# Softmax probabilities of the second attention layer: high parts on ScalarE, low parts on VectorE

## The chip, the cores and the metric

The kernel runs on the 8 cores of one Trainium2 chip. Two cores share one of four sequences: both hold the whole sequence of 512 tokens, and each computes the outputs of 256 of them. No data passes between cores. The metric is the device time of the slowest core, in microseconds (us).

## The reference

Two blocks follow each other. In each, `x` is normalised, goes through causal attention and through a feed-forward network, and the two are combined as `x + attention * silu(ffn)`. The first block has 16 heads of 16 and 4-bit weights in its network; the second, where the change lies, has 16 heads of 128 and a mixture of 16 experts.

```python
def _L1_attn_ref(query, w_q, b_q, w_k, b_k, w_v, b_v, w_o, b_o):
    q = (query @ w_q + b_q).reshape(B_, T_, NUM_HEADS, HEAD_SIZE)
    k = (query @ w_k + b_k).reshape(B_, T_, NUM_HEADS, HEAD_SIZE)
    v = (query @ w_v + b_v).reshape(B_, T_, NUM_HEADS, HEAD_SIZE)
    logits = jnp.einsum('bthd,bThd->bhtT', q, k) * jax.lax.rsqrt(jnp.float32(HEAD_SIZE))
    ...
    weights = jax.nn.softmax(logits, axis=-1)
    attn = jnp.einsum('bhtT,bThd->bthd', weights, v).reshape(B_, T_, NUM_HEADS * HEAD_SIZE)
    out = attn @ w_o + b_o
    return out
```

## The kernel before

Products keep nearly float32 accuracy by splitting each factor in two float16 parts: the high part is the rounded value, the low part is what is left. `split_product` (line 79) multiplies high by high, high by low and low by high, three matmuls for one product. So each intermediate result is copied out twice: once as high part (mostly ScalarE) and once as the difference (mostly VectorE or GpSimd).

`attention1` (line 1243) is the second layer's attention. It goes through the 16 heads in a software pipeline written out by hand, in one loop over the step `n` on each engine. In step `n`, TensorE projects the keys and queries of head `n + 3`, makes the scores of head `n + 2`, the weighted values of head `n`, the value projection of head `n + 1`, and the output product of head `n - 1`. Every engine runs its own list in order; semaphores tie the lists together. What depends on a head alternates between two buffers (`n % 2`).

A core has 256 rows of queries, in two strips of 128. Because of the causal mask one strip needs 512 keys and the other 256, so a head's probabilities are 128 x 768 (`PCOL`, `KEYS`, `FILLS`). They go through these steps:

- `maxima` (L1590, VectorE): scores from PSUM are scaled and masked into `ex`, and the row's extreme goes to `nbias`.
- `softmax_exp` (L1515, ScalarE): the exponential in place in `ex`, with the row sum in `rsum`.
- `probs` (VectorE): the reciprocal `rinv` of the row sums (L1598), then for each strip the scaling of `ex` in place (L1603, float32) and the cast to float16 into `pn` (L1604), the high part. `do` makes VectorE wait for its own last result.
- `probs_lo` (L1343, GpSimd): `ex` minus the high part, both strips in one operation of 128 x 768, into the low half of `pn`.
- `turn` (L1363): the queue of SyncE issues one transposing DMA for both parts, from `pn` to `pt`.
- `weighted` (TensorE): values times `pt`. Its result gets a high part in `at` on ScalarE (L1543) and a low part on VectorE, `output_lo` (L1608).

Keys, queries and values get their high parts on ScalarE in `high` (L1503, L1508) and their low parts on VectorE in `low` (L1574, L1578).

Beside this, weights for the later work stream in as pieces (`Pieces`, line 1156): SyncE's queue loads one (L1210, behind the transpose of the same step), ScalarE makes its high part (L1215, at the end of its step) and GpSimd its low part (L1224, behind the probabilities of the same step). The first 16 pieces fall in this stage, one in each step: ten of 128 x 1024, then four of 128 x 1600 and two of 128 x 1536. From step 2 on VectorE also carries one small part of the experts' router in each step (`route`).

The order of ScalarE's step is: key high, query high, two exponentials, output high, value high, piece. VectorE's is: key low, first maximum, query low, second maximum, router, probabilities, output low, value low.

Of the kernel before, what the change touches and what calls it, by code (L numbers as in the profile page):

```python
# [13 lines left out]
ALU = mybir.AluOpType  # L14
ACT = mybir.ActivationFunctionType
# [1227 lines left out]
def attention1(nc, A, xT, xo, mine, ident, ident_b, zeros, wqk, wv, wo, bqkv, experts, pieces, psum):  # L1243
# [4 lines left out]
    NI = H1  # L1248
    KEYS = [BLOCK * (j + 1) for j in range(NO)]
# [6 lines left out]
    with ExitStack() as c:  # L1256
# [45 lines left out]
        s_mm, biased, exp_done = sem("s_mm"), sem("bias_ready"), sem("exp_done")  # L1302
        pn_hi, pn_lo = sem("pn_hi"), sem("pn_lo")
        p_turned = [sem(f"p_turned{par}") for par in range(2)]
# [9 lines left out]
        def pieces_at(n):  # L1314
            return [n + 2] if 0 <= n + 2 < pieces.early else []

        with nc.Block() as block:
            @block.gpsimd
            def _(pool):
# [20 lines left out]

                def probs_lo(n):
                    pool.wait_ge(pn_hi, 2 * n + 2)
                    pool.tensor_tensor(pn[:, n % 2, 1, :], ex[:, n % 2, :], pn[:, n % 2, 0, :],  # L1343
                                       ALU.subtract).then_inc(pn_lo, 1)

                for n in range(-2, NI):
                    if n + 2 < NI:
                        probs_lo(n + 2)
                    for i in pieces_at(n):
                        pieces.low(pool, i)  # L1350

            @block.sync
            def _(sp):
# [3 lines left out]
                def turn(n):  # L1357

                    sp.wait_ge(pn_lo, n + 1)
                    if n >= 2:  # L1360
                        sp.wait_ge(av_mm, n - 1)
                        sp.wait_ge(p_turned[n % 2], 16 * (n // 2))
                    sp.dma_start_transpose(pt[:, n % 2, :, :, :].rearrange("p a b q -> p (a b) q"),  # L1363
                                           pn[:, n % 2, :, :].rearrange("p a k -> p (a k)")).then_inc(p_turned[n % 2], 16)
# [131 lines left out]
            def _(act):  # L1496
# [13 lines left out]
                def softmax_exp(n, f):  # L1510
# [5 lines left out]
                                   accum_out=rsum[:, n % 2, i:i + 1]).then_inc(exp_done, 1)  # L1516

                act.activation(idle[:, :], zeros[:, 0:1], ACT.Exp)
                for n in range(-3, NI):
# [24 lines left out]
                    if 0 <= n + 1 < NI:  # L1544
                        high(n + 1, 2)
                    for i in pieces_at(n):
                        pieces.high(act, i)

            @block.vector
            def _(dve):  # L1550
                step = Count(chain)

                def do(ins):
                    step(ins)
                    step.wait(dve)
# [25 lines left out]
                def maxima(n, f):  # L1581
# [5 lines left out]
                    if f == 0 and n >= 2:  # L1587
                        dve.wait_ge(exp_done, n * 2 - 2)
                        dve.wait_ge(pn_lo, n - 1)
                    dve.tensor_tensor_reduce(out=ex[:, n % 2, PCOL[i]:PCOL[i] + w], in0=SB[f][:, 0:w],  # L1590
# [3 lines left out]

                def probs(n):

                    dve.wait_ge(exp_done, n * 2 + 2)
                    do(dve.reciprocal(rinv[:, n % 2, :], rsum[:, n % 2, :]))  # L1598
                    if n >= 2:
                        dve.wait_ge(p_turned[n % 2], 16 * (n // 2))  # L1600
                    for i in FILLS:
                        s = slice(PCOL[i], PCOL[i] + KEYS[i])
                        do(dve.tensor_scalar(ex[:, n % 2, s], ex[:, n % 2, s], rinv[:, n % 2, i:i + 1], None, ALU.mult))  # L1603
                        dve.tensor_copy(pn[:, n % 2, 0, s], ex[:, n % 2, s]).then_inc(pn_hi, 1)  # L1604

# [79 lines left out]
                for n in range(-3, NI):  # L1685
# [19 lines left out]
                    if 0 <= n + 2 < NI:  # L1705
                        probs(n + 2)
                    if 0 <= n < NI:
                        output_lo(n)
                    if 0 <= n + 1 < NI:
                        low(n + 1, 2)  # L1710


# [217 lines left out]
```

## Time and profile before

| what | us |
|---|---|
| median of 3 runs (347.99 to 351.26) | 350.2 |
| the profiled execution's own time | 348.39 |
| its span, slowest core (core 0) | 346.6 |
| spans of the 8 cores | 339.4 to 346.6 |
| core 0: TensorE busy, share of the span | 301.7, 87% |
| VectorE busy | 276.7, 80% |
| ScalarE busy | 199.8, 58% |
| GpSimd busy | 180.2, 52% |

The span runs from the first to the last instruction of a core. The rows below are of this one execution, of core 0 where no other core is named. PE is TensorE, DVE VectorE, ACT ScalarE, POOL GpSimd, SPq the DMA queue of SyncE. A row of the timeline gives the start and the duration in microseconds; the brackets behind it give the idle time of the engine ahead of the instruction and what ended it.

### The profile page before, as it was taken

The numbers are of one execution on the slowest core, as the hardware profiler recorded it, in microseconds if no ns is written. First come the engines' busy times: TensorE is split into PE (matmuls) and PEld (weight loads), VectorE is DVE, ScalarE is ACT, GpSimd is POOL, SyncE is SP. The second block draws the span as 40 slices with busy tenths as digits, with TensorE's granted clock in tenths as the row PEclk, the third lists the DMA queues.
The fourth block names the chain that finished last, engine by engine and source line by source line (L and its number), as shares of the span: only waits on it lengthen the run. The fifth ranks groups of instructions, "written<-read, shape, count | busy, mean of one in ns | idle before, by whom it ended". The sixth has DMA issues, their size and how long they took to land. (4 is left out here: it accounts for less than half of the span.)

```text
span 346.6 us, 6920 instructions; the slowest of 8 cores (339.4 to 346.6 us)
## 1 busy us (share of the span) xinstructions
PE 301.7 (87%) x2565; PEld 199.2 (57%) x2565; DVE 276.7 (80%) x637; ACT 199.8 (58%) x354; POOL 180.2 (52%) x119
## 2 busy tenths in 40 slices
PE   6894929999899978999996899999999777988993
PEld 2341304555444644556554677877777665877882
DVE  5979894799998867678778678889999936789764
ACT  4536734456627665855567477787877615444431
POOL 8646303447544745672236745747678654566100
PEclk9996765899969999999999899999999999999998
DMA  7583496000000301230046856576988790650000
GB/s 170 130 185 108 142 220 174 11 4 1 2 1 0 123 4 61 73 115 0 2 117 122 222 127 168 121 153 191 184 219 170 168 221 16 191 182 17 2 0 30
DMA packets 41157, 35.95 MB, mean 104 GB/s; under 512 B 27938, under 2 KB 35620, under 8 KB 41124
## 3 DMA queue, kind: packets, MB, share of 16 engines
q1 hardware_dynamic: 41124, 35.51, 41.3%
q8 instruction: 20, 0.33, 0.4%
q14 instruction: 13, 0.11, 0.1%
HBM read 27.94 MB, written 1.25 MB: 84 GB/s over the span
## 5 line engine op out<-in xcount | busy, mean ns | idle before, releaser
L566 POOL TENSOR_TENSOR b_pT<-b_ex,b_pT 128x1280 f16<-128x1280 f32 x16 | 42.1, 2633 | 26.6 <-ACT b_pT L407 26.6
L86 PE MATMUL bank<-s_xT,b_wffn 128*128 128x512 f16 x192 | 53.6, 424 | 2.5 <-DVE b_g L1071 2.5
L1224 POOL TENSOR_TENSOR s_w<-s_stage_pieces,s_w 128x1600 f16<-128x1600 f32 (+2 forms) x13 | 39.7, 3052 | 15.1 <-ACT s_w L1215 14.6
L1343 POOL TENSOR_TENSOR a_pn<-a_ex,a_pn 128x768 f16<-128x768 f32 x16 | 26.3, 1643 | 31.7 <-DVE a_pn L1604 19.8
L889 ACT ACTIVATE b_ex<-bank 128x512 f32<-128x512 f32 (+1 forms) x48 | 21.8, 526 | 36.0 <-PE bank L630 36.0
L395 POOL TENSOR_TENSOR b_hT<-b_gp,b_hT 128x512 f16<-128x512 f32 x15 | 20.5, 1365 | 37.7 <-ACT b_hT L895 37.7
L86 PE MATMUL bank<-s_xo,s_w 128*128 128x256 f16 x300 | 35.2, 273 | 0.5 <-DVE m_gb L1833 0.5
L86 PEld LDWEIGHTS bank<-s_xT,b_wffn 128*128 128x128 f16 x192 | 18.4, 105 | 24.7 <-issue 7.1
L86 PEld LDWEIGHTS bank<-s_xo,s_w 128*128 128x128 f16 x300 | 29.2, 98 | 4.3 <-DVE m_gb L1833 0.8
L961 DVE CUSTOM_DVE_ANT_0 b_masked<-bank,b_causal 128x512 bf16<-128x512 f32 (+1 forms) x64 | 27.4, 485 | 3.7 <-PE bank L598 3.7
L86 PE MATMUL bank<-b_wdown,b_hT 128*128 128x256 f16 x192 | 24.1, 276 | 2.6 <-POOL b_hT L395 2.4
L86 PE MATMUL bank<-a_pt,a_vv 128*128 128x256 f16 (+1 forms) x192 | 18.4, 246 | 8.0 <-DMA a_pt<-a_pn 4.6
L86 PE MATMUL bank<-s_wv,s_xT 128*128 128x128 f16 x384 | 25.3, 225 | 0.0
L86 PE MATMUL bank<-s_xT,s_wqk 128*128 128x512 f16 x96 | 23.8, 385 | 1.6 <-DVE a_kk L1574 0.8
L1515 ACT ACTIVATE a_ex<-a_ex,a_nbias 128x512 f32<-128x512 f32 (+1 forms) x32 | 19.6, 614 | 9.2 <-DVE a_nbias L1590 8.5
L86 PEld LDWEIGHTS bank<-s_wv,s_xT 128*128 128x128 f16 x384 | 23.3, 101 | 0.2
L1215 ACT ACTIVATE s_w<-s_stage_pieces 128x1600 f16<-128x1600 f32 (+2 forms) x13 | 18.6, 1428 | 6.8 <-DMA s_stage_pieces<-in_w 6.8
L86 PE MATMUL bank<-s_w,m_hT 128*128 128x256 f16 x150 | 18.4, 273 | 4.5 <-DVE m_hT L1827 4.4
L86 PEld LDWEIGHTS bank<-a_pt,a_vv 128*128 128x128 f16 x192 | 15.7, 98 | 10.6 <-issue 5.5
L86 PEld LDWEIGHTS bank<-b_wdown,b_hT 128*128 128x128 f16 x192 | 17.7, 99 | 5.9 <-POOL b_hT L395 3.5
L598 PE MATMUL bank<-b_ks,b_qs 48*128 48x512 f16 (+1 forms) x64 | 13.7, 328 | 8.2 <-DVE b_nm L961 6.2
L86 PEld LDWEIGHTS bank<-s_w,m_hT 128*128 128x128 f16 x150 | 14.3, 98 | 7.2 <-DVE m_hT L1827 5.6
(228 smaller groups left out, 691.4 us busy)
## 6 DMA issues: line engine op xcount, KB each, us to landing
s_stage_pieces<-in_w SPq DMA_DIRECT2D x8, 800.0 KB, 4.7
fp_codes<-in_codes SPq DMA_DIRECT2D x6, 512.0 KB, 9.7
s_stage_pieces<-in_w SPq DMA_DIRECT2D x4, 768.0 KB, 4.6
b_stage<-in_wqk SPq DMA_DIRECT2D x4, 512.0 KB, 3.9
s_stage_pieces<-in_wo SPq DMA_DIRECT2D x4, 512.0 KB, 3.9
s_stage_pieces<-in_wqk SPq DMA_DIRECT2D x4, 512.0 KB, 4.4
fp_scale_hi<-scale_rows_hi SPq DMA_DIRECT2D x6, 256.0 KB
fp_scale_lo<-scale_rows_lo SPq DMA_DIRECT2D x6, 256.0 KB
```

The source lines that it names most:

```text
L86: mm = pe.matmul(out, lhs[c][a], rhs[c][b], start=start and c == 0 and i == 0, stop=stop and c == n - 1 and i == 2, skip_group_check=True)
L395: eng.tensor_tensor(hT[:, s % 2, 1, :], gp[:, :], hT[:, s % 2, 0, :], ALU.subtract).then_inc(h_lo, 1)
L566: pool.tensor_tensor(pT[:, h % 2, 1, :], ex[:, h % 2, :], pT[:, h % 2, 0, :], ALU.subtract).then_inc(p_lo, 1)
L598: mm = pe.matmul(X[b][:, col:col + w], q[:, i * P:(i + 1) * P], k[:, 0:w], start=True, stop=True, skip_group_check=True)
L889: act.activation(ex[:, h % 2, c0:c1], X[b][:, 0:c1 - c0], ACT.Exp).then_inc(exp_done, 1)
L961: ins = dve.tensor_tensor_reduce(out=masked[:, b * T + col:b * T + col + w], in0=X[b][:, col:col + w], in1=causal[:, T - w:T], scale=-1.0, ...
L1215: act.activation(hi, full, ACT.Copy).then_inc(self.hi_done, 1)
L1224: eng.tensor_tensor(lo, full, hi, ALU.subtract).then_inc(self.lo_done, 1)
L1343: pool.tensor_tensor(pn[:, n % 2, 1, :], ex[:, n % 2, :], pn[:, n % 2, 0, :], ALU.subtract).then_inc(pn_lo, 1)
L1515: act.activation(s, s, ACT.Exp, bias=nbias[:, n % 2, i:i + 1], scale=-1.0, accum_out=rsum[:, n % 2, i:i + 1]).then_inc(exp_done, 1)
```

## The change

GpSimd's `probs_lo` goes. `probs` is split in three: VectorE keeps the reciprocal (`inverse`), ScalarE makes the high parts straight from the unscaled exponentials, with the reciprocal as the scale of a copy (`probs_high`), and VectorE makes each strip's low part in one operation, exponential times reciprocal minus high part (`probs_lo`). `ex` is no longer overwritten. `pn_lo` now counts twice for a head. ScalarE's two copies stand between the value's high part and the weight piece; VectorE's two operations stand at the end of its step, behind the value's low part, and each waits for its high part.

```diff
--- before.py
+++ after.py
@@ -1300,7 +1300,7 @@
 
         p_mm, p_hi, p_lo = ([sem(f"{n}_{e}") for n in "qkv"] for e in ("mm", "hi", "lo"))
         s_mm, biased, exp_done = sem("s_mm"), sem("bias_ready"), sem("exp_done")
-        pn_hi, pn_lo = sem("pn_hi"), sem("pn_lo")
+        rinv_done, pn_hi, pn_lo = sem("rinv_done"), sem("pn_hi"), sem("pn_lo")
         p_turned = [sem(f"p_turned{par}") for par in range(2)]
         av_mm, ao_hi, ao_lo, wo_mm = sem("av_mm"), sem("ao_hi"), sem("ao_lo"), sem("wo_mm")
         others = sem("others_loaded")
@@ -1338,14 +1338,7 @@
                 pool.tensor_tensor(wg[:, 1], wg32[:, :, :], wg[:, 0], ALU.subtract).then_inc(g_lo, 1)
                 pool.tensor_tensor(bo[:, 1, :], bost, bo[:, 0, :], ALU.subtract).then_inc(g_lo, 1)
 
-                def probs_lo(n):
-                    pool.wait_ge(pn_hi, 2 * n + 2)
-                    pool.tensor_tensor(pn[:, n % 2, 1, :], ex[:, n % 2, :], pn[:, n % 2, 0, :],
-                                       ALU.subtract).then_inc(pn_lo, 1)
-
                 for n in range(-2, NI):
-                    if n + 2 < NI:
-                        probs_lo(n + 2)
                     for i in pieces_at(n):
                         pieces.low(pool, i)
 
@@ -1356,7 +1349,7 @@
 
                 def turn(n):
 
-                    sp.wait_ge(pn_lo, n + 1)
+                    sp.wait_ge(pn_lo, 2 * n + 2)
                     if n >= 2:
                         sp.wait_ge(av_mm, n - 1)
                         sp.wait_ge(p_turned[n % 2], 16 * (n // 2))
@@ -1514,6 +1507,15 @@
                     s = ex[:, n % 2, PCOL[i]:PCOL[i] + w]
                     act.activation(s, s, ACT.Exp, bias=nbias[:, n % 2, i:i + 1], scale=-1.0,
                                    accum_out=rsum[:, n % 2, i:i + 1]).then_inc(exp_done, 1)
+
+                def probs_high(n):
+                    act.wait_ge(rinv_done, n + 1)
+                    if n >= 2:
+                        act.wait_ge(p_turned[n % 2], 16 * (n // 2))
+                    for i in FILLS:
+                        s = slice(PCOL[i], PCOL[i] + KEYS[i])
+                        act.activation(pn[:, n % 2, 0, s], ex[:, n % 2, s], ACT.Copy,
+                                       scale=rinv[:, n % 2, i:i + 1]).then_inc(pn_hi, 1)
 
                 act.activation(idle[:, :], zeros[:, 0:1], ACT.Exp)
                 for n in range(-3, NI):
@@ -1543,6 +1545,8 @@
                         act.activation(at[:, n % 2, 0, :], AO[:, 0:OWN], ACT.Identity, bias=bv[:, n:n + 1]).then_inc(ao_hi, 1)
                     if 0 <= n + 1 < NI:
                         high(n + 1, 2)
+                    if 0 <= n + 2 < NI:
+                        probs_high(n + 2)
                     for i in pieces_at(n):
                         pieces.high(act, i)
 
@@ -1586,22 +1590,23 @@
                         dve.wait_ge(mask_done, 1)
                     if f == 0 and n >= 2:
                         dve.wait_ge(exp_done, n * 2 - 2)
-                        dve.wait_ge(pn_lo, n - 1)
+                        dve.wait_ge(pn_lo, 2 * n - 2)
                     dve.tensor_tensor_reduce(out=ex[:, n % 2, PCOL[i]:PCOL[i] + w], in0=SB[f][:, 0:w],
                                              in1=unseen.rearrange("p a k -> p (a k)")[:, 2 * BLOCK - w:2 * BLOCK],
                                              scale=-SC, scalar=-MASKED, op0=ALU.add, op1=ALU.min,
                                              accum_out=nbias[:, n % 2, i:i + 1]).then_inc(biased, 1)
 
-                def probs(n):
-
+                def inverse(n):
                     dve.wait_ge(exp_done, n * 2 + 2)
-                    do(dve.reciprocal(rinv[:, n % 2, :], rsum[:, n % 2, :]))
-                    if n >= 2:
-                        dve.wait_ge(p_turned[n % 2], 16 * (n // 2))
-                    for i in FILLS:
+                    dve.reciprocal(rinv[:, n % 2, :], rsum[:, n % 2, :]).then_inc(rinv_done, 1)
+
+                def probs_lo(n):
+                    for f, i in enumerate(FILLS):
                         s = slice(PCOL[i], PCOL[i] + KEYS[i])
-                        do(dve.tensor_scalar(ex[:, n % 2, s], ex[:, n % 2, s], rinv[:, n % 2, i:i + 1], None, ALU.mult))
-                        dve.tensor_copy(pn[:, n % 2, 0, s], ex[:, n % 2, s]).then_inc(pn_hi, 1)
+                        dve.wait_ge(pn_hi, 2 * n + f + 1)
+                        dve.scalar_tensor_tensor(out=pn[:, n % 2, 1, s], in0=ex[:, n % 2, s],
+                                                 scalar=rinv[:, n % 2, i:i + 1], in1=pn[:, n % 2, 0, s],
+                                                 op0=ALU.mult, op1=ALU.subtract).then_inc(pn_lo, 1)
 
                 def output_lo(n):
                     dve.wait_ge(ao_hi, n + 1)
@@ -1703,11 +1708,13 @@
                     if ROUTE_STEP <= n < ROUTE_STEP + ROUTE_PARTS:
                         route(n - ROUTE_STEP)
                     if 0 <= n + 2 < NI:
-                        probs(n + 2)
+                        inverse(n + 2)
                     if 0 <= n < NI:
                         output_lo(n)
                     if 0 <= n + 1 < NI:
                         low(n + 1, 2)
+                    if 0 <= n + 2 < NI:
+                        probs_lo(n + 2)
 
 
 def mixture(nc, A, x, xT, xo, x_own, mine, zeros, experts, pieces, stored, psum):
```

ScalarE, in the step that makes the probabilities of head 3, before. Names: `a_kk`, `a_qq`, `a_vv` keys, queries and values, `a_at` the attention output, `s_wqk` a weight piece.

```order
L1515 ACTIVATE a_ex,a_rsum<-a_ex,a_nbias 128x512 [waits a_bias_ready]
L1515 ACTIVATE a_ex,a_rsum<-a_ex,a_nbias 128x256 [waits a_bias_ready]
L1543 ACTIVATE a_at<-bank,s_bv 128x256 [waits a_av_mm]
L1508 ACTIVATE a_vv<-bank 128x512 [waits a_av_mm,a_v_mm]
L1215 ACTIVATE s_wqk<-s_stage_pieces 128x1024 [waits piece_loaded1]
L1503 ACTIVATE a_kk<-bank,s_bk 128x512 [waits a_s_mm,a_k_mm]
```

And with the change:

```order
L1508 ACTIVATE a_ex,a_rsum<-a_ex,a_nbias 128x512 [waits a_bias_ready]
L1508 ACTIVATE a_ex,a_rsum<-a_ex,a_nbias 128x256 [waits a_bias_ready]
L1545 ACTIVATE a_at<-bank,s_bv 128x256 [waits a_av_mm]
L1501 ACTIVATE a_vv<-bank 128x512 [waits a_av_mm,a_v_mm]
L1517 ACTIVATE a_pn<-a_ex,a_rinv 128x512 [waits a_p_turned1,a_rinv_done]
L1517 ACTIVATE a_pn<-a_ex,a_rinv 128x256
L1215 ACTIVATE s_wqk<-s_stage_pieces 128x1024 [waits piece_loaded1]
L1496 ACTIVATE a_kk<-bank,s_bk 128x512 [waits a_s_mm,a_k_mm]
```

Two instructions stand between the value's high part and the piece; the first waits for the reciprocal and for an earlier transpose. Everything behind them, first the piece and the next head's key high part, now stands behind that wait as well.

VectorE, in the same step, from the reciprocal on, before (`bank` is PSUM):

```order
L1598 RECIPROCAL a_rinv<-a_rsum 128x2 [waits a_exp_done]
L1603 TENSOR_SCALAR a_ex<-a_ex,a_rinv 128x512 [waits a_p_turned1,a_chain]
L1604 CAST a_pn<-a_ex 128x512 [waits a_chain]
L1603 TENSOR_SCALAR a_ex<-a_ex,a_rinv 128x256
L1604 CAST a_pn<-a_ex 128x256 [waits a_chain]
L1608 SCALAR_TENSOR_TENSOR a_at<-bank,s_bv,a_at 128x256 [waits a_ao_hi]
L1578 TENSOR_TENSOR a_vv<-bank,a_vv 128x512 [waits a_v_hi]
L1574 SCALAR_TENSOR_TENSOR a_kk<-bank,s_bk,a_kk 128x512 [waits a_k_hi]
L1590 ISA a_ex,a_nbias<-bank,a_unseen 128x512 [waits a_pn_lo,a_exp_done,a_s_mm]
```

And with the change:

```order
L1601 RECIPROCAL a_rinv<-a_rsum 128x2 [waits a_exp_done]
L1613 SCALAR_TENSOR_TENSOR a_at<-bank,s_bv,a_at 128x256 [waits a_ao_hi]
L1582 TENSOR_TENSOR a_vv<-bank,a_vv 128x512 [waits a_v_hi]
L1607 SCALAR_TENSOR_TENSOR a_pn<-a_ex,a_rinv,a_pn 128x512 [waits a_pn_hi]
L1607 SCALAR_TENSOR_TENSOR a_pn<-a_ex,a_rinv,a_pn 128x256 [waits a_pn_hi]
L1578 SCALAR_TENSOR_TENSOR a_kk<-bank,s_bk,a_kk 128x512 [waits a_k_hi]
L1594 ISA a_ex,a_nbias<-bank,a_unseen 128x512 [waits a_pn_lo,a_exp_done,a_s_mm]
```

The output's and the value's low parts moved up directly behind the reciprocal. The two operations on the probabilities stand between the value's low part and the next head's key low part.

## Rows read from the trace of the kernel before

**Rows 1.** Cores: span, then mean granted TensorE clock.
```profile
core 0: 346.6 us, clock 0.941
core 4: 343.8 us, clock 0.945
```

**Rows 2.** Windows: busy PE, PEld, DVE, ACT, POOL; then PEclk, DMA share, GB/s.
```profile
224.00:230.00 6.00, 6.00 (x63) 4.69 (x62) 5.34 (x17) 4.58 (x10) 3.83 (x3) 1.00 0.64 153
```

**Rows 3.** Timeline, one step: start us, us, engine, line, what, xcount [idle before].
```profile
222.28 0.69 ACT L1503 ACTIVATE a_kk<-bank,s_bk 128x512 f16<-128x512 f32 x1 [0.41 <-PE bank L86]
223.00 0.75 DVE L1574 SCALAR_TENSOR_TENSOR a_kk<-bank,s_bk,a_kk 128x512 f16<-128x512 f32 x1 [0.21 <-ACT a_kk L1503]
223.67 0.68 DVE L1590 CUSTOM_DVE_ANT_0 a_ex<-bank,a_unseen 128x512 f32<-128x512 f32 x1
224.40 0.72 ACT L1515 ACTIVATE a_ex<-a_ex,a_nbias 128x512 f32<-128x512 f32 x1
225.78 0.46 ACT L1543 ACTIVATE a_at<-bank,s_bv 128x256 f16<-128x256 f32 x1
226.24 0.60 ACT L1508 ACTIVATE a_vv<-bank 128x512 f16<-128x512 f32 x1
226.73 1.05 ACT L1215 ACTIVATE s_wv<-s_stage_pieces 128x1024 f16<-128x1024 f32 x1
228.19 0.69 ACT L1503 ACTIVATE a_kk<-bank,s_bk 128x512 f16<-128x512 f32 x1 [0.41 <-PE bank L86]
```

**Rows 4.** Scaling copies on ScalarE (line query: duration ns min/median/max).
```profile
L1811 ACT ACTIVATE s_x_own<-s_x,s_mine x1: 710/710/710, 326.4 to 326.4; 128x512 f32<-128x512 f32 x1
```

**Rows 5.** Groups by line and shape, 176 to 290 us: busy us, mean ns.
```profile
L1343 POOL TENSOR_TENSOR a_pn<-a_ex,a_pn 128x768 f16<-128x768 f32 x16 | 26.3, 1643 | 31.7 <-DVE a_pn L1604 19.8 <-ACT s_wo L1215 4.3 <-ACT s_wv L1215 4.3
L1515 ACT ACTIVATE a_ex<-a_ex,a_nbias 128x256 f32<-128x256 f32 x16 | 8.1, 506 | 0.7 <-DVE a_nbias L1590 0.2
L1215 ACT ACTIVATE s_w<-s_stage_pieces 128x1600 f16<-128x1600 f32 x5 | 7.6, 1530 | 0.0
L1567 DVE SCALAR_TENSOR_TENSOR a_unseen<-a_sees,s_mine,a_unseen 128x256 bf16<-128x256 bf16 x1 | 0.5, 483 | 0.0
```

**Rows 6.** Timeline, start of the stage on core 0.
```profile
182.87 0.15 DVE L1598 RECIPROCAL a_rinv<-a_rsum 128x2 f32<-128x2 f32 x1
186.24 0.72 ACT L1515 ACTIVATE a_ex<-a_ex,a_nbias 128x512 f32<-128x512 f32 x1 [0.89 <-DVE a_nbias L1590]
186.69 1.56 SPq L1363 DMA_TRANSPOSE a_pt<-a_pn  x1
187.49 0.58 ACT L1508 ACTIVATE a_vv<-bank 128x512 f16<-128x512 f32 x1
187.96 1.04 ACT L1215 ACTIVATE s_wqk<-s_stage_pieces 128x1024 f16<-128x1024 f32 x1
188.91 0.68 ACT L1503 ACTIVATE a_kk<-bank,s_bk 128x512 f16<-128x512 f32 x1
192.24 1.15 PE L86 MATMUL bank<-a_pt,a_vv 128*128 128x256 f16 x12 [3.48 <-DMA a_pt<-a_pn]
```

**Rows 7.** The first values' product after that wait, core 0 and core 4.
```profile
193.22 2.72 PE L86 MATMUL bank<-s_wv,s_xT 128*128 128x128 f16 x24
192.92 1.50 PE L86 MATMUL bank<-s_wv,s_xT 128*128 128x128 f16 x24
```

**Rows 8.** Timeline, end of the stage on core 0.
```profile
265.95 3.23 POOL L1224 TENSOR_TENSOR s_w<-s_stage_pieces,s_w 128x1600 f16<-128x1600 f32 x1
267.18 2.03 DVE L1672 TENSOR_SCALAR a_rank<-a_rank 128x32 f32<-128x32 f32 x1
279.50 1.42 SPq L1363 DMA_TRANSPOSE a_pt<-a_pn  x1
284.41 1.15 PE L86 MATMUL bank<-a_pt,a_vv 128*128 128x256 f16 x12 [1.11 <-DMA a_pt<-a_pn]
```

**Rows 9.** Last stage: one VectorE operation with both inputs in SBUF (ns min/median/max).
```profile
L1827 DVE TENSOR_TENSOR m_hT<-m_gp,m_hT x13: 426/693/2777, 292.0 to 340.1; 128x512 f16<-128x512 f32 x12, 128x256 f16<-128x256 f32 x1
```


## The prediction

> **What bounds the kernel now.** First the cores: core 0 has the longest span, 346.6 us, the next-worst named here, core 4, 343.8 [rows 1]. The profiled execution took 348.39 us, so 1.8 us lie around the span; the sum below is made against it and then moved to the median of the runs shown, 350.2. Then the windows of the stretch that the diff touches, the second layer's attention (about 175 to 288 us on core 0): in its middle TensorE is busy 6.00 of 6.00 us at full clock, VectorE 5.34, ScalarE 4.58, GpSimd 3.83 [rows 2]. Then the timeline of one step: the keys' high part of one head starts on ScalarE at 222.28 and of the next at 228.19, so a step lasts 5.91 us, and both times ScalarE had waited 0.41 us for TensorE [rows 3]. TensorE paces the middle. It does not pace the ends: at the start it waits 3.48 us for the first turned probabilities [rows 6], and at the end 1.11 us for the last ones, behind a VectorE that waited for GpSimd on the way [rows 8].
>
> **The change, part by part.**
>
> GpSimd loses 16 operations of 1.64 us [rows 5], 26.3 us, none of them replaced there. In the middle GpSimd has room, so this alone is worth nothing there. At the start and the end it stood in a row: last cast, 1.64 us, transpose.
>
> VectorE loses the scaling and the cast of both strips and gets one operation for each strip. Its nearest rows are the operation of the same kind on 512 columns, 0.75 us [rows 3], and on 256 columns from SBUF, 0.48 us [rows 5]. VectorE stays inside its step. Its order also changes: the attention output's low part no longer stands behind the probabilities, but in the middle TensorE is never idle [rows 2], so no one there waits for it and nothing is gained.
>
> ScalarE gets two operations a step. The trace has a copy with a per-partition scale on 128x512 from SBUF, 0.710 us [rows 4]; for 256 columns the nearest is the exponential, 0.506 us [rows 5]. Operations that follow each other on ScalarE start about 0.1 us before the one ahead has ended (226.24 plus 0.60 is 226.84, the next starts at 226.73 [rows 3]), so the pair takes 0.61 + 0.40 = 1.01 us of the queue. Bounds: if the scale costs nothing over the plain 0.60 of row 226.24, 0.85 us; if nothing overlaps, 1.22 us.
>
> **Whether that hides.** By busy time it would: 4.58 + 1.0 is under 5.91. But ScalarE's queue is part of a ring with VectorE. Key high part (ScalarE) releases key low part (VectorE), behind it stands the masked maximum, that releases the exponentials (ScalarE), behind them stand output high, value high, now the new pair, the weight piece, and the next key high part. Start to start, from rows: key high to key low 0.72; to the maximum 0.67; to the first exponential 0.73 [rows 3]; two exponentials 1.25 (186.24 to 187.49 [rows 6], where nothing was awaited between them; 1.38 in the middle, 224.40 to 225.78, where the second one waited for its maximum); output high 0.36 (0.46 less the overlap); value high 0.49; weight piece 0.95 (1.05 less the overlap) [rows 3]. That is 5.17 before, I take 5.15, and TensorE's 5.91 covers it. With the pair it is 6.16, over 5.91: the ring takes over from TensorE, a step grows by 0.25 us, and TensorE idles that much. For the four steps that carry a 1600-column piece, 1.53 instead of 1.05 [rows 5], the ring is 6.64. The maximum's queue on VectorE has the new low parts ahead of it, but they end 0.95 us after the 256-column operation started on ScalarE and the next key low part is released 2.07 us after it, so they lie beside other work.
>
> **The walk on core 0.** Start: the reciprocal of head 0 ends at 183.02 [rows 6]; the pair runs from 183.05, the first weight piece follows at 184.06 and the third key high part at 185.01. Low parts: the first can start at 183.8, the two take 0.7 and 0.45, and I allow 0.2 for GpSimd's bias subtraction that runs at this point (an estimate), so the transpose is issued at 185.15 instead of 186.69 [rows 6], 1.5 earlier. It landed 5.5 us after issue, so TensorE resumes at 190.7 instead of 192.24. Ring: 185.01 + 0.72 + 0.66 + 0.72 gives the exponentials at 187.11, value high 188.36, pair 188.84, piece 189.85, fourth key high part 190.80, against 188.91 before [rows 6]: here the ring is 1.9 late. On core 0 that is under cover of the long wait and of the slow stretch behind it: the values' product took 2.72 us there and 1.50 on core 4 at full clock [rows 7].
>
> Middle: from the fourth key high part to the last one are eight steps with short pieces and four with long ones: 190.80 + 8 x 6.16 + 0.15 (an estimate for the router's tanh) + 4 x 6.64 = 266.8. Before, the last key high part stood at 263.8 (228.19 plus six steps of 5.91 and 0.2), so the ring is now 3.0 late.
>
> End: before, VectorE fell behind. The router's scaling of 32 columns took 2.03 us and ended at 269.21, 0.03 after GpSimd's 3.23 us operation [rows 8]: it waited for GpSimd. The scalings of the probabilities are operations of the same kind and open to the same wait; they leave with the change, the 32-column one stays. Walking on from 266.8: exponentials of head 14 at 268.9, its reciprocal at 271.3 (behind the 32-column one, which ends with GpSimd's 1600-column piece at about 270.2), pair to 272.36, four VectorE operations (2.1 us start to start) to 273.45, maximum and exponentials of head 15 at 274.2, output high 275.4, value high 275.8, pair from 276.3, low parts done 278.15. The transpose is issued at 278.2 instead of 279.50 and takes the same 4.9 us: TensorE's last weighted product at 283.1 instead of 284.41 [rows 8]. The last stage starts behind a barrier and moves as one piece.
>
> Sum on core 0: 283.1 - 284.4 = -1.3 us, made of about -1.5 to -2 at the start, +5 in the middle (partly taken up by core 0's own slow stretch), and the rest back at the end. Core 4 has no slow values' product (1.2 us less to win), so it gains about nothing and stays just under core 0's 345.3. I take -1.0: 347.4 for a profiled execution like this one, 349.2 against the median.
>
> **What speaks against the change.** A VectorE operation of the last stage that reads two SBUF tensors took 0.426 to 0.693 us alone and up to 2.78 beside GpSimd [rows 9]. The new low parts read two SBUF tensors. Here I expect no meeting: a piece on GpSimd now starts right behind its high part and ends 4.8 us after that high part began, and the next low parts start about 6.3 after it, 1.5 us of room.
> The Trainium skill, page "SBUF — State Buffer", section "Who interferes with whom", says that a VectorE instruction with two SBUF inputs contends with a GpSimd instruction that reads SBUF, the later one blocked for the whole of the earlier; rows 9 agree (2777 against 693 ns). By that rule a meeting is all or nothing, which is the third rival.
>
> **The rivals.**
> 1. TensorE still paces (the ring is shorter than I add up, under 5.91). For it: today's 0.41 us wait and ScalarE's 4.58 of 6. Against it: the ring's terms are start-to-start times from rows. Then the last key high part stays at 263.8, the end takes the same 16.3 us from it, the last product starts at 280.1: -4.3, and with the start's 1.5 it is -5.8, 344.4 us.
> 2. The ring is longer: the spacings of the middle hold (1.38 and 0.46 in place of 1.25 and 0.36), so 6.4 and 6.9. Fourteen steps of 0.25 more: +3.5 - 1.3 = +2.2, 352.4 us; with the pair at its upper 1.22 another 3, over 1% slower.
> 3. Slower through one mechanism: the new low parts meet GpSimd's 1600- and 1536-column pieces. Price up to 2.1 us (2.78 less 0.69) in each of six steps, less 1.1 us of slack: +6, 355 us. It decides once a piece's load lands over 1.5 us late, since that is the room.
> That the change fails to do what it says can be excluded by the order: GpSimd has none of these operations left.
>
> **How the numbers follow.** Forecast 0.60 (its own range 347.5 to 351.5), rival 1 0.14, rival 2 0.17, rival 3 0.09. Within 1% of 350.2, about what a measurement here can tell from no change, is 346.7 to 353.7. Faster: rival 1 and 0.03 of the forecast, 0.17. Slower: rival 3 and about half of rival 2, 0.17. Same: 0.66. The range leaves out rival 3 and half of rival 1: 345.0 to 354.0.
>
> **What would show it.** Right: ScalarE's key high parts 6.1 to 6.3 us apart with no wait for TensorE before them, 6.6 to 6.7 in the four long steps; TensorE with a short wait for a low part in every step; its first long wait near 1 us; copies with scale of 0.71 and 0.50 us; last transpose near 278 us of core 0's span. Wrong: steps of 5.91, or low parts of over 1 us beside GpSimd, or steps over 6.4.

## The result and the profile after

The changed kernel took 350.82 us, median of 20 runs (347.75 to 359.92), against 348.05 us of 20 runs of the kernel before beside it: ratio 1.0117, 95% interval 1.009 to 1.0144. It is slower by 1.2% (0.9 to 1.4). In a second measurement (experiment 5) the ratio was 1.0143, interval 1.0079 to 1.0208. The forecast was 349.2, 1.0 us under the kernel before, and "no difference". That 350.82 lies close to it is luck: the kernel before now has a median of 348.05 instead of 350.2.

In some executions, of either kernel, four cores or all run at a lower granted clock and the time is some per cent longer: medians here are of all runs, ratios and intervals leave such runs out, and in the profiles of experiments 1 to 4, where cores 0 to 3 have the lower clock, I read cores 4 to 7 unless all eight are named.

The profiled execution took 349.64 us. Its slowest core is core 2; rows of after are of core 2. The spans [rows 1 of before] are now:

```profile
core 0: 343.6 us, clock 0.953
core 2: 347.9 us, clock 0.948
core 6: 346.3 us, clock 0.953
```

The six microseconds of the middle with the same bounds as in [rows 2], in the windows view (busy PE, PEld, DVE, ACT, POOL, then clock, DMA share, GB/s):

```profile
224.00:230.00 6.00, 5.97 (x61) 4.51 (x60) 4.66 (x14) 4.94 (x12) 2.13 (x1) 1.00 0.65 153
```

The timeline of one step, to be laid beside [rows 3]:

```profile
226.46 0.68 ACT L1496 ACTIVATE a_kk<-bank,s_bk 128x512 f16<-128x512 f32 x1
227.17 0.75 DVE L1578 SCALAR_TENSOR_TENSOR a_kk<-bank,s_bk,a_kk 128x512 f16<-128x512 f32 x1 [0.77 <-ACT a_kk L1496]
227.84 0.68 DVE L1594 CUSTOM_DVE_ANT_0 a_ex<-bank,a_unseen 128x512 f32<-128x512 f32 x1
228.56 0.72 ACT L1508 ACTIVATE a_ex<-a_ex,a_nbias 128x512 f32<-128x512 f32 x1 [1.06 <-DVE a_nbias L1594]
229.80 0.45 ACT L1545 ACTIVATE a_at<-bank,s_bv 128x256 f16<-128x256 f32 x1
230.16 0.58 ACT L1501 ACTIVATE a_vv<-bank 128x512 f16<-128x512 f32 x1
230.64 1.11 ACT L1517 ACTIVATE a_pn<-a_ex,a_rinv 128x512 f16<-128x512 f32 x2
231.38 1.15 DVE L1607 SCALAR_TENSOR_TENSOR a_pn<-a_ex,a_rinv,a_pn 128x512 f16<-128x512 f32 x2
231.65 1.05 ACT L1215 ACTIVATE s_wo<-s_stage_pieces 128x1024 f16<-128x1024 f32 x1
232.60 0.67 ACT L1496 ACTIVATE a_kk<-bank,s_bk 128x512 f16<-128x512 f32 x1
```

From key high part to key high part it is 6.14 us. Before, both of them began behind a wait of 0.41 us for TensorE; now neither waits, and the only idle time of ScalarE in the step is 1.06 us ahead of the exponentials, for VectorE's maximum. That is the ring which was predicted, at the length predicted (6.16).

Groups by line and shape, which answer to [rows 4, 5]:

```profile
L1607 DVE SCALAR_TENSOR_TENSOR a_pn<-a_ex,a_rinv,a_pn 128x512 f16<-128x512 f32 x16 | 12.1, 757 | 0.8 <-ACT a_pn L1517 0.8
L1517 ACT ACTIVATE a_pn<-a_ex,a_rinv 128x512 f16<-128x512 f32 x16 | 11.5, 716 | 0.3 <-DVE a_rinv L1601 0.2
L1517 ACT ACTIVATE a_pn<-a_ex,a_rinv 128x256 f16<-128x256 f32 x16 | 8.0, 499 | 0.0
L1607 DVE SCALAR_TENSOR_TENSOR a_pn<-a_ex,a_rinv,a_pn 128x256 f16<-128x256 f32 x16 | 7.7, 479 | 0.0
```

The start of the stage, which answers to [rows 6], and then its end, which answers to [rows 8]:

```profile
183.82 1.56 SPq L1356 DMA_TRANSPOSE a_pt<-a_pn  x1
185.38 1.47 PE L86 MATMUL bank<-s_xT,s_wqk 128*128 128x512 f16 x6 [1.70 <-DVE a_kk L1578]
188.56 1.16 PE L86 MATMUL bank<-a_pt,a_vv 128*128 128x256 f16 x12
189.56 1.50 PE L86 MATMUL bank<-s_wv,s_xT 128*128 128x128 f16 x24
...
272.22 3.10 POOL L1224 TENSOR_TENSOR s_w<-s_stage_pieces,s_w 128x1536 f16<-128x1536 f32 x1 [3.56 <-ACT s_w L1215]
275.35 0.34 SPq L1210 DMA_DIRECT2D s_stage_pieces<-in_w  x1
276.30 1.87 SPq L1356 DMA_TRANSPOSE a_pt<-a_pn  x1
283.60 1.41 PE L86 MATMUL bank<-a_pt,a_vv 128*128 128x256 f16 x12 [3.71 <-DMA a_pt<-a_pn]
284.81 1.48 PE L86 MATMUL bank<-s_wo,a_at 128*128 128x256 f16 x6
286.09 2.29 PE L86 MATMUL bank<-s_xo,s_w 128*128 128x256 f16 x12
```

At the start the 3.48 us wait for the turned probabilities [rows 6] is gone, and with it the slow stretch: the values' product takes 1.50 us on all eight cores, where in the profile before it took 1.90 to 2.74 on five (0, 1, 5, 6, 7) and 1.50 on three.

At the end TensorE waits 3.71 us for the last transpose, where it waited 1.11 before. The transpose needed 7.30 us from its issue to TensorE's product. Cores begin this stage 3 to 6 us apart, so all times from here on count from a core's own first key high part (175.46 on core 2 after, 176.62 on core 0 before), written with a plus: the last transpose is issued at +100.84 here and was at +102.88 on core 0 before.

Three rows of core 0 before show what stood ahead of its last transpose (that of 279.50 [rows 8]), in the timeline:

```profile
273.32 3.10 POOL L1224 TENSOR_TENSOR s_w<-s_stage_pieces,s_w 128x1536 f16<-128x1536 f32 x1
276.45 0.34 SPq L1210 DMA_DIRECT2D s_stage_pieces<-in_w  x1
277.83 1.64 POOL L1343 TENSOR_TENSOR a_pn<-a_ex,a_pn 128x768 f16<-128x768 f32 x1 [1.41 <-DVE a_pn L1604]
```

In both kernels SyncE's queue issues the load of weight piece 16 (800 KB) ahead of the last transpose, as soon as GpSimd has done the low part of piece 14, whose buffer it fills (276.42, load at 276.45; after 275.32, load at 275.35). Before, GpSimd's own probabilities operation came next, and the transpose followed 3.05 us behind the load; now it follows 0.95 us behind. Means over the 8 cores:

| | before | after |
|---|---|---|
| key high part of head 3 | +12.29 | +14.18 |
| key high part of head 15 | +85.9 (84.5 to 87.2) | +89.7 |
| load of piece 16 issued | +98.53 | +99.88 |
| last transpose issued | +101.58 | +100.83 |
| from there to TensorE's product | 4.80 | 6.99 |
| last weighted product | +106.38 | +107.82 |
| start of the last stage (its first copy on ScalarE) | +110.45 | +112.72 |
| rest of the span | 57.60 | 57.88 |

So the transpose is 0.75 us earlier and the product that uses it 1.44 us later; of this the later issue of the load is 1.35. A further 0.83 us comes behind the wait: on four cores (2, 4, 5, 6) TensorE's three products of that place ran slower, on core 2 1.41, 1.48 and 2.29 us where core 0 before has 1.15, 0.82 and 1.47, and the last stage began 5.73 us behind the weighted product instead of 4.07. The windows view gives the granted clock there, after on core 2:

```profile
283.60:287.60 4.00, 4.00 (x26) 3.07 (x27) 0.48 (x1) 0.47 (x1) 0.00 (x0) 0.59 0.31 128
```

and before on core 0:

```profile
284.40:288.40 4.00, 3.77 (x36) 3.18 (x36) 0.48 (x1) 0.47 (x1) 0.00 (x0) 1.00 0.42 166
```

0.59 against 1.00: for most of these four microseconds TensorE had the lower of its two levels, 1.2 GHz instead of 2.4.

### The profile page after: what moved, and what is told of

It is laid out like the page before. It is cut to its first block and busy times, and to the rows that moved or that the text cites. A ratio compares the mean times of both kernels' runs of the same rounds, so it can differ in the third digit from the quotient of the medians.

```text
span 347.9 us, 6904 instructions; the slowest of 8 cores (340.9 to 347.9 us)
## 1 busy us (share of the span) xinstructions
PE 301.7 (87%) x2565; PEld 197.8 (57%) x2565; DVE 266.7 (77%) x605; ACT 212.0 (61%) x386; POOL 153.8 (44%) x103
## 5 line engine op out<-in xcount | busy, mean ns | idle before, releaser
L86 PE MATMUL bank<-s_xT,b_wffn 128*128 128x512 f16 x192 | 51.0, 408 | 3.8 <-DVE b_g L1071 3.8
L86 PE MATMUL bank<-s_xo,s_w 128*128 128x256 f16 x300 | 36.0, 276 | 0.5 <-DVE m_gb L1840 0.5
L86 PEld LDWEIGHTS bank<-s_xT,b_wffn 128*128 128x128 f16 x192 | 17.7, 102 | 24.7 <-DVE b_g L1071 4.8
L86 PE MATMUL bank<-s_wv,s_xT 128*128 128x128 f16 x384 | 24.1, 219 | 0.0
L1578 DVE SCALAR_TENSOR_TENSOR a_kk<-bank,s_bk,a_kk 128x512 f16<-128x512 f32 x16 | 12.0, 751 | 13.7 <-ACT a_kk L1496 13.7
L86 PEld LDWEIGHTS bank<-s_wv,s_xT 128*128 128x128 f16 x384 | 22.2, 98 | 0.2
L86 PE MATMUL bank<-a_kk,a_qq 128*128 128x512 f16 (+1 forms) x96 | 18.2, 326 | 1.0 <-DVE a_qq L1578 0.9
```

The source lines that it names most:

```text
L86: mm = pe.matmul(out, lhs[c][a], rhs[c][b], start=start and c == 0 and i == 0, stop=stop and c == n - 1 and i == 2, skip_group_check=True)
L1578: dve.scalar_tensor_tensor(out=dst[:, n % 2, 1, :], in0=(JB[1], KB(n))[j][:, 0:w], scalar=(bq, bk)[j][:, n:n + 1], in1=dst[:, n % 2, 0, :] ...
```

## Experiments

Times against the kernel before are of runs on the same chip. Experiments 1 to 4 ran together, 5 to 8 together and 9 to 11 together.

**Theory A**: the change loses because the load of piece 16 now stands close ahead of the last transpose. **Rivals**: the longer ring by itself, or a traffic that belongs to the changed kernel, costs the time.

**1. The changed kernel, last transpose ahead of the load.**

```diff
                     if 0 <= i - 2 < NI:
                         turn(i - 2)
-                    pieces.load(sp, i)
+                        if i - 2 == NI - 1:
+                            pieces.load(sp, i - 1)
+                    if i != NI:
+                        pieces.load(sp, i)
```

> The changed kernel with one reordering: SyncE's queue issues the last transpose ahead of the load of piece 16 (800 KB) instead of 0.95 us behind it. Theory A (the load slows the last transpose): it lands 4.4 to 5.5 us after issue instead of the 7.0 us mean over the cores, TensorE's last wait falls from 3.7 to about 1.5 us, its clock stays full behind it, and the time falls by 2 to 3.5 us, to about 1% below the changed kernel, ratio to before 1.000 to 1.005. Theory B (the longer ring in the middle is the whole loss and the slow landing is chance or other traffic): landing stays near 7 us, ratio stays 1.009 to 1.014.

Measured 345.99 us, ratio to the kernel before 0.9936 (0.9881 to 0.999). The transpose is issued where it was, +100.8, and needs 4.76 us in the mean of all cores (4.33 on cores 4 to 7) instead of 6.99. No weighted product takes over 1.15 us. Theory A holds: the loss of 1.2% is gone with one swap in the queue, and the ratio is under the 1.000 to 1.005 that was expected.

**2. The kernel before, same swap.**

> The kernel before with the same reordering. There the load went out 3.05 us ahead of the last transpose, which landed after 4.8 us in the mean. Theory A: little left to win, 0 to 0.5 us of landing, ratio 0.997 to 1.001; if the load had been slowing it fully, 4.8 would fall too, to 3.9 as the median of all transposes, at most 1 us. Theory B: no difference, 1.000.

Measured 349.72 us, ratio 0.9971 (0.9867 to 1.0075): the interval is too wide to decide. The transpose needed 4.18 us to the product on cores 4 to 7.

**3. The kernel before, load held back.** The load waits for VectorE's last cast, and so stands 1.72 us ahead of the transpose instead of 3.05.

```diff
+                    if i == NI:
+                        sp.wait_ge(pn_hi, 2 * NI)
                     pieces.load(sp, i)
```

> The kernel before with the load of piece 16 held back until VectorE's last cast, so that it goes out about 1.7 us ahead of the last transpose instead of 3.05. Nothing else is moved. Theory A: landing grows from 4.8 to about 6 to 6.5 us, TensorE's last wait grows by as much, and the time grows by 1 to 3 us, ratio 1.003 to 1.010 (more where the clock falls after the wait). Theory B: landing stays under 5.5 us, ratio 1.000.

Measured 349.96 us, ratio 0.9994 (0.9932 to 1.0056): the expected loss of 0.3 to 1.0% did not show, and the interval leaves room for its lower part only. But the transpose needed 6.12 us in the mean of all cores, 1.3 more than in the kernel before (6.54 on cores 4 to 7, where the kernel before has 4.93). The transpose acts as Theory A says; what it costs in time, this run leaves open.

**4. Experiment 1, with ScalarE's gap filled.** The high parts of pieces 2 to 9 move from the end of the step into ScalarE's idle time ahead of the exponentials (1.06 us above), out of the ring's way.

```diff
+                    if 0 <= n < 8:
+                        for i in pieces_at(n):
+                            pieces.high(act, i)
                     if 0 < n + 2 < NI:
                         softmax_exp(n + 2, 0)
...
                         probs_high(n + 2)
-                    for i in pieces_at(n):
-                        pieces.high(act, i)
+                    if not 0 <= n < 8:
+                        for i in pieces_at(n):
+                            pieces.high(act, i)
```

> The reordering of e1, and ScalarE makes the high parts of pieces 2 to 9 in the 1.06 us in which it waits for the maximum, ahead of the exponentials, instead of at the end of its step. Ring theory: the ring loses 0.95 us, 6.14 becomes about 5.2, so TensorE paces again and these eight steps take 5.91 us, with its wait for low parts gone; 1.8 to 2 us less than e1, ratio to before 0.994 to 1.000. Rival (ScalarE's queue as a whole, not the ring, is what is full): the steps stay at 6.1 and the time is that of e1.

Measured 346.96 us, ratio 0.9889 (0.9807 to 0.9972). Timeline of ScalarE, core 5:

```profile
228.39 0.68 ACT L1499 ACTIVATE a_kk<-bank,s_bk 128x512 f16<-128x512 f32 x1
229.94 0.47 ACT L1499 ACTIVATE a_qq<-bank,s_bq 128x256 f16<-128x256 f32 x1 [0.87 <-PE bank L86]
230.31 1.05 ACT L1215 ACTIVATE s_wo<-s_stage_pieces 128x1024 f16<-128x1024 f32 x1
231.26 0.71 ACT L1511 ACTIVATE a_ex<-a_ex,a_nbias 128x512 f32<-128x512 f32 x1
234.30 0.68 ACT L1499 ACTIVATE a_kk<-bank,s_bk 128x512 f16<-128x512 f32 x1
```

The step is 5.91 us again, with a wait for TensorE in it: TensorE paces, with the same work on ScalarE as in the change. Order, not the amount of work, made the 6.14. The last five of the eight changed steps are 5.91 us on each of cores 4 to 7. How much of the time this brings is not shown: the intervals of experiments 1 and 4 overlap. On core 5 the last transpose is 2.7 us earlier than in experiment 1 (+98.11 against +100.80).

**5. The change, unaltered, once more.**

> The changed kernel unchanged, on the same chip as the next three. Theory A: last landing 6 to 8 us, ratio to before about 1.012.

Measured 349.38 us, ratio 1.0143 (1.0079 to 1.0208). Again 0.95 us between load and transpose, 7.32 us to the product, and six cores with slow products behind it.

**6. Experiment 4, the long pieces in the gap too** (`0 <= n < 14`).

> As e4, with the long pieces' high parts (pieces 10 to 15) also made ahead of the exponentials. Ring alone would give 1.53 - 1.06 = 0.47 us more than 5.2, under TensorE's 5.91, so another 2.9 us less than e4 by kh15. But GpSimd's 3.23 us then start about 3.7 us after the key high part and run over the new low parts: by the third rival's mechanism (two SBUF inputs meet GpSimd) the 512-column low parts of these steps take 1 to 2.5 us instead of 0.757, and steps stay at 6.5 or longer. If they don't meet, low parts stay at 0.76 and steps are 5.91.

Measured 346.62 us, ratio 1.0018 (0.9983 to 1.0054), slower than 4, and than 7 beside which it ran. Timeline of GpSimd and VectorE, then ScalarE, core 6:

```profile
240.78 3.22 POOL L1224 TENSOR_TENSOR s_w<-s_stage_pieces,s_w 128x1600 f16<-128x1600 f32 x1 [4.46 <-ACT s_w L1215]
243.33 1.22 DVE L1614 SCALAR_TENSOR_TENSOR a_pn<-a_ex,a_rinv,a_pn 128x512 f16<-128x512 f32 x1
...
258.15 1.54 ACT L1215 ACTIVATE s_w<-s_stage_pieces 128x1600 f16<-128x1600 f32 x1 [1.06 <-DMA s_stage_pieces<-in_w]
...
265.74 3.10 POOL L1224 TENSOR_TENSOR s_w<-s_stage_pieces,s_w 128x1536 f16<-128x1536 f32 x1 [2.68 <-ACT s_w L1215]
265.92 2.95 DVE L1684 TENSOR_SCALAR a_rank<-a_rank 128x32 f32<-128x32 f32 x1
269.77 1.12 ACT L1520 ACTIVATE a_pn<-a_ex,a_rinv 128x512 f16<-128x512 f32 x2 [2.12 <-DVE a_rinv L1608]
```

Here is the meeting of the prediction's third rival. The low part of 512 columns took 1.22 us beside GpSimd's 1600 columns (757 ns alone), and the router's 32 columns took 2.95 us and ended at 268.87, 0.03 us behind GpSimd's operation; ScalarE stood 2.12 us behind them, and once 1.06 us behind a load that its new place asks for too early. The Trainium skill, page "SBUF — State Buffer", section "Who interferes with whom", says that in VectorE's 2-port modes, which a `tensor_scalar` can enter, whoever issues first keeps the shared port pair for its whole instruction and the other waits it out. By that rule the 32 columns should end right behind GpSimd's operation, and here they do.

**7. Experiment 4, with the long pieces in two halves.** One half's high part at the end of its step, the other in the next step's gap, GpSimd's low part in halves too. ScalarE's loop, in part:

```diff
+                    if n > 8:
+                        for i in pieces_at(n - 1):
+                            pieces.high_half(act, i, 1)
                     if 0 < n + 2 < NI:
                         softmax_exp(n + 2, 0)
...
                         probs_high(n + 2)
...
+                    if n >= 8:
+                        for i in pieces_at(n):
+                            pieces.high_half(act, i, 0)
```

> As e4, with each long piece cut in two halves on ScalarE and GpSimd: first half at the end of the step (0.86 us), second in the gap ahead of the next step's exponentials. Ring theory: 5.2 + 0.76 = 5.96 us a long step instead of 6.61, so 2.5 us less than e4 by the last key high part; GpSimd's halves (about 1.65 us each) end before the next low parts start, so those stay at 0.76 us. Ratio to before 0.983 to 0.992. Rival: loads of 800 KB land too late for the earlier use, and ScalarE waits for the DMA.

Measured 341.51 us, ratio 0.9897 (0.9847 to 0.9947): with 8 the lowest ratio but for experiment 4, and a narrower interval. One of its last two long steps, ScalarE on core 6:

```profile
249.85 0.68 ACT L1527 ACTIVATE a_kk<-bank,s_bk 128x512 f16<-128x512 f32 x1
250.82 0.47 ACT L1527 ACTIVATE a_qq<-bank,s_bq 128x256 f16<-128x256 f32 x1 [0.29 <-PE bank L86]
251.20 0.86 ACT L1228 ACTIVATE s_w<-s_stage_pieces 128x800 f16<-128x800 f32 x1
255.04 0.86 ACT L1228 ACTIVATE s_w<-s_stage_pieces 128x800 f16<-128x800 f32 x1
255.81 0.68 ACT L1527 ACTIVATE a_kk<-bank,s_bk 128x512 f16<-128x512 f32 x1
```

5.96 us instead of 6.62; the first two long steps take 6.14 and 6.25. The last transpose stands at +96.75 in the mean, and the last stage begins at +105.10 against +113.40 in experiment 5, run beside it: 8.3 us, and the times differ by 7.9.

**8. The same, with piece 1 in the gap as well.**

> As e7, with piece 1 in the gap as well, which brings the fourth key high part forward by 0.95 us (14.18 to 13.2 us after the first). TensorE waits for the first turned probabilities there anyhow, so at most 0.4 us less than e7.

Measured 341.87 us, ratio 0.99 (0.9858 to 0.9942): nothing more. The key high part of head 3 came at +13.23 instead of +14.18, but that of head 6 where it was in experiment 7 (31.2 to 32.8, there 30.7 to 32.3): TensorE paces from there.

**9. The kernel before, load directly ahead of the transpose.** As experiment 3, with the wait on GpSimd's probabilities operation (`sp.wait_ge(pn_lo, NI)`), so that 0.45 us remain.

> The kernel before, with the load of piece 16 held until the probabilities of head 15 are complete, so that it is issued directly ahead of the last transpose (some 0.4 us) instead of 3.05 us. Nothing of the change is in it. Theory A (the load just ahead of the transpose is what the changed kernel pays for): the last transpose needs 6.6 to 7.5 us from issue to TensorE's weighted product (4.80 in the mean before, 6.12 with 1.72 us between them, 6.99 in the changed kernel with 0.95), on some cores TensorE runs slower behind the wait, and the time is 0.5 to 1.5% above the kernel before. Rival (the long landing belongs to the changed kernel's other work): landing under 5.5 us and ratio within 0.3% of 1.

Measured 349.69 us, ratio 1.0103 (1.0065 to 1.0141). Timeline, core 2:

```profile
275.14 0.35 SPq L1210 DMA_DIRECT2D s_stage_pieces<-in_w  x1
275.59 2.03 SPq L1363 DMA_TRANSPOSE a_pt<-a_pn  x1
283.64 2.08 PE L86 MATMUL bank<-a_pt,a_vv 128*128 128x256 f16 x12 [4.70 <-DMA a_pt<-a_pn]
285.51 0.84 PE L86 MATMUL bank<-s_wo,a_at 128*128 128x256 f16 x3
```

Nothing of the change is in this kernel, and it shows a loss of the change's size: 7.13 us to the product, all eight cores with 5.4 to 5.7 us from there to the last stage instead of 4.07, and 1%. With experiment 1 this settles Theory A against the rival that the loss belongs to the changed kernel's other work: the place of the load brings the loss without the change, and takes it away with the change.

**10 and 11. Experiments 1 and 2 once more.**

> The changed kernel with the last transpose issued ahead of the load of piece 16, once more, on another occasion. Theory A: again 0.3 to 0.9% under the kernel before, landing 4.4 to 5.0 us in the mean, no weighted product of over 1.2 us. Rival (the gain of the first time was the chip's): ratio 1.00 to 1.015, as the changed kernel itself.

> The kernel before with the same reorder, once more. Theory A: its landing was 4.80 us with 3.05 us between load and transpose, so there is 0.2 to 0.5 us to win: ratio 0.997 to 1.001. Rival (the reorder helps any kernel as much): ratio 0.985 to 0.99, which would say that the changed kernel's loss does not lie there alone.

Measured 344.75 us, ratio 0.9982 (0.9961 to 1.0003), for the changed kernel with the swap, and 345.52 us, 0.9992 (0.9965 to 1.002), for the kernel before with it. The product follows 4.48 and 4.69 us behind the transpose. The gain of experiment 1 came back smaller, and its interval reaches past 1: with the swap the change is worth nothing that I can claim. The swap on the kernel before is worth nothing either, as it should: its 3.05 us had nearly been enough. Experiment 11 also shows this kernel without the slow stretch at the start of the stage, on all eight cores: its last transpose stands at +100.1 to +100.6, the change's in the profiles of after and experiments 5 and 10 at +100.8 to +101.0.

**What the landings show.** Landings read from the view of DMA issues, on core 2 after, first the load and then the transpose:

```profile
s_stage_pieces<-in_w SPq DMA_DIRECT2D x1, 800.0 KB, 6.8
a_pt<-a_pn SPq DMA_TRANSPOSE x1, 7.2
```

The load lands at 275.35 + 6.8 = 282.15, the transpose at 276.30 + 7.2 = 283.50, 1.35 us behind it. The same over all eight cores of each kernel, in means (us):

| kernel | load ahead by | load lands after | transpose lands behind the load | transpose to product | load to product |
|---|---|---|---|---|---|
| before | 3.05 | 5.31 | 2.4 (1.4 to 4.0) | 4.80 | 7.85 |
| experiment 3 | 1.72 | 6.30 | 1.40 | 6.12 | 7.84 |
| after | 0.94 | 6.46 | 1.33 | 6.99 | 7.93 |
| experiment 5 | 0.95 | 6.78 | 1.35 | 7.32 | 8.27 |
| experiment 9 | 0.45 | 5.95 | 1.49 | 7.13 | 7.58 |
| experiments 1, 10, 11 | load behind | | | 4.76, 4.48, 4.69 | |

With the load close ahead, the transpose comes out some 1.4 us behind the load (1.2 to 1.6 on all 32 cores of rows two to five), whenever it was issued, and the product in the mean 7.6 to 8.3 us behind the issue of the load. Without a load ahead it needs 4.5 to 4.8. On the kernel before, four cores (0, 2, 6, 7) had it at about 1.4 already, and on the four others the load had landed after 4.2 to 4.4 us, 2.9 to 4.0 ahead of the transpose. The Trainium skill, page "DMA: Bandwidth & Descriptors", section "Two DMAs through the same engine are not ordered", says that within one queue of one DMA engine descriptors start in order. By that rule a transpose that is issued earlier behind the same load gains nothing; the table agrees.

The packets show the order itself. Those of the load are of 6400 bytes (800 KB in 128 rows), those of the transpose are under 512. The view of DMA packets, on core 2 after, from 276.30 to 279.70 and from 279.80 to 283.20:

```profile
DMA packets 117, 0.75 MB, mean 220 GB/s; under 512 B 0, under 2 KB 0, under 8 KB 117
DMA packets 1620, 0.65 MB, mean 192 GB/s; under 512 B 1581, under 2 KB 1581, under 8 KB 1619
```

For 3.4 us behind its issue at 276.30 the transpose moved nothing; the load did. In experiment 10 it is the other way round. On core 5 the transpose is issued at 273.27 and the load at 274.76, and from 274.40 to 277.50 all packets but one are the transpose's:

```profile
DMA packets 1409, 0.38 MB, mean 122 GB/s; under 512 B 1408, under 2 KB 1408, under 8 KB 1408
```

Whether a load on another queue would hold the transpose as well, no run shows.

## Why the prediction was wrong

- **The ring, right.** 6.14 us for 6.16, and 6.62 for 6.64 in the long steps, on all cores; head 3's key high part at +14.18 (190.80 less 176.62 is +14.18), head 15's at +89.7 for the +90.2 forecast. The scaled copies took 716 and 499 ns for 710 and 506. Rival 1 (TensorE paces) and rival 2 (a longer ring) are out. Experiment 4 confirms the cause: the same ScalarE work outside the ring gives 5.91.
- **Low parts, right.** 757 and 479 ns, no meeting with GpSimd, so rival 3 is out for the change itself. Its mechanism is real: experiment 6 brought it about.
- **The start, right for the transpose, wrong for what TensorE waits for.** Transpose at +8.36 (before +10.07), 1.7 earlier for 1.5; the product 2.5 us earlier than on core 0 before. But the ring took it back at once, as the walk had it. The walk kept a wait of near 1 us for the turned probabilities and the slow stretch behind it as cover; measured is 1.70 us for a key's low part, no wait for the probabilities, and no slow stretch.
- **The last transpose's issue, right for core 0, too narrow for the kernel.** Forecast +101.58, measured +100.83; core 0 had +102.88. But I took the walk from core 0, whose stage had begun with TensorE's slow stretch. The cores without it had +100.1 to +100.6 before, and the change brings every core to +100.8 to +101.0: it has no slow stretch, but its longer ring costs the cores that had none before 0.2 to 0.7 us at this place. In the prediction this was one clause, on core 4 ("it gains about nothing").
- **The step that failed: the last transpose "takes the same 4.9 us".** It took 6.99 in the mean. I had walked ScalarE, VectorE and GpSimd to the issue of the transpose, and not the load that stands ahead of it in SyncE's queue. That load hangs on GpSimd's low part of piece 14, which hangs on ScalarE's high part of it, which is in the ring. On core 0 the load is issued at +99.83 before and +99.90 after, and the product comes at +107.79 and +107.90: two microseconds of an earlier transpose bought nothing. On the other cores the load became later with the ring, from +97.1 (core 2) to +99.9. In the mean the product is 1.44 us later; on core 0, for which I had -1.3, it is 0.11 later.
- **What I had no term for: TensorE's clock behind the longer wait.** 1.66 us on each core that it hits, 0.83 in the mean of this execution. As the metric is the slowest core, I take it that a cost that hits half of the cores is paid in most runs; single profiles can't show that.

Together, the last stage begins 2.27 us later in the mean of the two executions shown. The measured 4.1 us (1.17% of 348.05) is more. The executions of before differ by how many cores meet the slow stretch: five of eight in the profile shown, four of eight in experiment 9, none in experiment 11, where the last stage began at +109.06 in the mean and +109.71 at the latest, against +113.40 and +114.93 in experiment 5, which is 4.3 and 5.2 us. Experiment 11 carries the swap and ran on another chip than experiment 5, so this only says that 4.1 us lies within what the profiles span; how often the kernel before meets the slow stretch I can't say from single profiles.

What stays open: why the load itself takes anything from 4.2 to 7.9 us, how the 4.1 us divide, of which the two profiles shown hold 2.27, and why the clock falls on one core and not on another behind a like wait.

## What to carry to other kernels

When a change moves the end of a chain that passes through a DMA queue, walk the queue too: what is issued just ahead of the transfer on which an engine waits, and what that now hangs on. A transfer that nothing waits for soon belongs behind one that is waited for. And where two engines that run their lists in order form a ring, look for the idle time inside the ring before you count busy time: with the weight piece's copy at the end of the ring a step took 0.23 us more than TensorE's 5.91, and with it in the gap nothing more.

## What the hardware showed unexpectedly

- An 800 KB load 0.45 to 1.7 us ahead of a DMA transpose on one queue held its data back until 1.2 to 1.6 us behind the load's own landing. In the changed kernel the product came 2.2 us later behind its transpose; the kernel before, with the load moved there, lost 1% (experiment 9).
- TensorE's clock fell from the 2.4 to the 1.2 GHz level behind 18 of the 24 last waits of after, experiment 5 and experiment 9, which lasted 2.5 to 4.7 us, and behind none of the 24 of before and experiments 10 and 11, which lasted 0.4 to 1.7. Among the long ones length did not decide: 3.50 us left it up on one core and 2.78 took it down on another.
- A VectorE scaling of 32 columns took 2.95 us beside a GpSimd operation of 3.10 (experiment 6), 0.78 at the same place in the changed kernel (core 2), where it also ended 0.03 us behind a GpSimd operation.
